# Gate and up projections as seven products per 2x2 block of tiles, with the weights cast on ScalarE in half-size pieces

## The diff under test

Two chunks of gate (or of up) and two halves of the 1024 tokens form a 2x2 block, and the model dimension is split in two as well. Each of the 44 rounds (even ones gate, odd ones up) computes one such block by seven products of eight matmuls, 128x128 by 128x512, where the kernel before uses eight such products. The left factors are fixed sums of transposed activations, built once in `xc` while the second layer norm runs. The right factors are four weight blocks, cast by ScalarE, and five sums or differences of them, made by VectorE (`blend`); these are whole numbers of at most 256 and are exact in bf16. The seven products are combined by ScalarE and VectorE into four 128x512 tiles; two products are accumulated in PSUM on top of another. Silu and the gated product then run on 128x512 tiles. Weights come in 512 KB pieces in four staging buffers, the down projection's too; those are still cast by VectorE. The down projection's loop is the same but for its pieces of half size and the order of its PSUM banks.

```diff
-STG = 3
-RING = 6
-AHEAD = 4
+STG = 4
+RING = 12
+AHEAD = 8
+SLOTS = 11
+PIECES = 4 * NH
...
+    m.xc = [at("xc%d" % i, [128, 8, 512], BF16, 80 + 8 * i) for i in range(7)]
+    m.stg = [at("stg%d" % i, [128, 1024], I32, 168 + 4 * i) for i in range(STG)]
+    m.b12 = at("b12", [128, 1024], BF16, 184)
+    m.b21 = at("b21", [128, 1024], BF16, 186)
+    m.wc = [at("wc%d" % i, [128, 1024], BF16, 188 + 2 * i if i < 2 else 156 + 2 * i if i < 6 else 180 + 2 * i if i < 10 else 64)
+            for i in range(SLOTS)]
...
+BLOCKS = ((1, 1), (0, 1), (0, 0), (1, 0))
+B22, B12, B11, B21 = range(4)
+M5, M3, M1, M2, M4, M6, M7 = range(7)
+NM = NH
+OUT = {"c12": (0, 1), "c21": (1, 0), "c22": (1, 1), "c11": (0, 0)}
+BANKS_Y = (4, 5, 6, 7, 2, 3, 0, 1)
+def piece_cast(s, n):
+    return s.act if n < PIECES else s.dve
+def slot(m, i, r):
+    return m.wc[(7 * i + r) % SLOTS]
+def product_bank(m, i, r):
+    return m.ps_m[(5 * i + {M6: M3, M7: M1}.get(r, r)) % 8]
...
-    def gate_up(hc, which, nt):
-        g = 2 * hc + which
-        pp = (m.ps_up if which else m.ps_gate)[hc % 2]
-        for c in range(16):
-            i = t.matmul(pp[:, nt * 512:(nt + 1) * 512], m.ring[g % RING][:, c * 128:(c + 1) * 128],
-                         m.h2T[:, c:c + 1, nt * 512:(nt + 1) * 512], start=(c == 0), stop=(c == 15))
-        return i
-    t.wait_ge(*s.dve.at("h2T", 3))
-    t.wait_ge(*s.act.at("h2T", 3))
+    def product(i, r):
+        if r in (M5, M2):
+            t.wait_ge(*s.act.at("cast", 4 * i + (B22 if r == M5 else B11)))
+        else:
+            t.wait_ge(*s.dve.at("mix", i, r))
+        n = 5 * i + r - 8
+        if r == M6:
+            t.wait_ge(*s.dve.at("c12", i))
+        elif r == M7:
+            t.wait_ge(*s.dve.at("c22 part", i))
+        elif n >= 0:
+            if n % 5 == M5:
+                t.wait_ge(*s.act.at("c5", n // 5))
+            elif n % 5 == M3:
+                t.wait_ge(*s.dve.at("c22", n // 5))
+            elif n % 5 == M1:
+                t.wait_ge(*s.dve.at("c11", n // 5))
+            elif n % 5 == M2:
+                t.wait_ge(*s.act.at("c2", n // 5))
+            else:
+                t.wait_ge(*s.dve.at("c21", n // 5))
+        fresh = r not in (M6, M7)
+        for c in range(8):
+            j = t.matmul(product_bank(m, i, r)[:, :], slot(m, i, r)[:, c * 128:(c + 1) * 128], m.xc[r][:, c, :],
+                         start=(fresh and c == 0), stop=(c == 7), skip_group_check=not fresh)
+        j.then_inc(*pe.up("m", i, r))
     t.wait_ge(*s.dve.at("x1", 7, 3))
-    for which in range(2):
-        t.wait_ge(*s.dve.at("cast", which))
-        gate_up(0, which, 0)
+    t.wait_ge(*s.dve.at("tok sum", 3))
+    product(0, M5)
+    product(0, M3)
     turn(7)
-    t.wait_ge(*s.dve.at("h2T", 7))
-    t.wait_ge(*s.act.at("h2T", 7))
-    for hc in range(NH):
-        for which in range(2):
-            g = 2 * hc + which
-            if hc:
-                t.wait_ge(*s.dve.at("cast", g))
-            if hc >= 2:
-                t.wait_ge(*(s.dve.at("act", hc - 2) if which else s.act.at("silu", hc - 2)))
-            for nt in range(1 if hc == 0 else 0, 2):
-                i = gate_up(hc, which, nt)
-            i.then_inc(*pe.up("gate up", hc, which))
-            pe.also("used", g)
+    t.wait_ge(*s.dve.at("cross sum", 7))
+    product(0, M1)
+    t.wait_ge(*s.dve.at("left read", 7))
+    product(0, M2)
+    t.wait_ge(*s.act.at("right", 7))
+    product(0, M4)
+    product(0, M6)
+    t.wait_ge(*s.dve.at("cross less", 7))
+    product(0, M7)
+    for i in range(1, NM):
+        product(i, M5)
+        product(i, M3)
+        product(i, M1)
+        product(i, M2)
+        product(i, M4)
+        product(i, M6)
+        product(i, M7)
...
+    def left_first(tt):
+        half, cols = tt // 4, slice(tt % 4 * 128, (tt % 4 + 1) * 128)
+        turned, x11 = m.ps_t2[:, 0:8, :], m.xc[M3][:, :, cols]
+        v.wait_ge(*s.pe.at("h2 turned", tt, 0))
+        if half == 0:
+            v.tensor_copy(x11, turned).then_inc(*dve.up("left read", tt))
+        else:
+            v.tensor_sub(m.xc[M6][:, :, cols], turned, x11).then_inc(*dve.up("left less", tt))
+    def left_rest(tt):
+        half, cols = tt // 4, slice(tt % 4 * 128, (tt % 4 + 1) * 128)
+        turned = m.ps_t2[:, 0:8, :]
+        x11, x22, less = m.xc[M3][:, :, cols], m.xc[M4][:, :, cols], m.xc[M7][:, :, cols]
+        v.wait_ge(*s.act.at("right", tt))
+        if half == 0:
+            v.wait_ge(*dve.at("left read", tt))
+            v.tensor_add(m.xc[M5][:, :, cols], x11, less).then_inc(*dve.up("tok sum", tt))
+            return
+        v.tensor_add(m.xc[M1][:, :, cols], x11, x22).then_inc(*dve.up("cross sum", tt))
+        v.tensor_add(m.xc[M2][:, :, cols], turned, x22).then_inc(*dve.up("left read", tt))
+        v.tensor_sub(less, less, x22).then_inc(*dve.up("cross less", tt))
+    def blend(i, r):
+        if i >= NM:
+            return
+        b11, b22 = slot(m, i, M2), slot(m, i, M5)
+        x, y, op, casts = {M3: (m.b12, b22, ALU.subtract, (B22, B12)), M1: (b11, b22, ALU.add, (B22, B11)),
+                           M4: (m.b21, b11, ALU.subtract, (B11, B21)), M6: (b11, m.b12, ALU.add, (B12, B11)),
+                           M7: (m.b21, b22, ALU.add, (B22, B21))}[r]
+        v.wait_ge(*s.act.at("cast", 4 * i + casts[1]))
+        n = 7 * i + r - SLOTS
+        if n >= 0:
+            v.wait_ge(*s.pe.at("m", n // 7, n % 7))
+        elif r >= 2:
+            v.wait_ge(*s.pe.at("o", 7, 3))
+            if r >= 6 or i:
+                v.wait_ge(*s.pe.at("h2 turned", 7, 1))
+        v.tensor_tensor(slot(m, i, r)[:, :], x[:, :], y[:, :], op).then_inc(*dve.up("mix", i, r))
+    def gated(i, which, c):
+        if i % 2 == 0:
+            return
+        a, b = OUT[which]
+        hc = i // 2 * 2 + b
+        after()
+        v.wait_ge(*s.act.at("silu", i - 1, which))
+        v.scalar_tensor_tensor(m.act[hc][:, a * 512:(a + 1) * 512], c[:, :], m.sup_c[:, hc:hc + 1],
+                               m.gate[:, b, a * 512:(a + 1) * 512], ALU.mult, ALU.mult).then_inc(*dve.up("act", i, which))
...
-    for hc in range(NH):
-        for g in (2 * hc + AHEAD, 2 * hc + AHEAD + 1):
-            cast(g)
-        v.wait_ge(*s.pe.at("gate up", hc, 1))
-        v.wait_ge(*s.act.at("silu", hc))
-        v.scalar_tensor_tensor(m.act[hc][:, :], m.ps_up[hc % 2][:, :], m.sup_c[:, hc:hc + 1], m.gate[hc % 2][:, :],
-                               ALU.mult, ALU.mult).then_inc(*dve.up("act", hc))
+        if tt:
+            left_rest(tt - 1)
+        if tt == 4:
+            blend(0, M3)
+    left_first(7)
+    blend(0, M1)
+    left_rest(7)
+    blend(0, M4)
+    blend(0, M6)
+    blend(0, M7)
+    for i in range(NM):
+        c5 = m.c5[i % 2]
+        v.wait_ge(*s.pe.at("m", i, M3))
+        v.wait_ge(*s.act.at("c5", i))
+        if i >= 2 and i % 2:
+            v.wait_ge(*s.act.at("silu", i - 1, "c12"))
+        v.tensor_add(m.c3[:, :], product_bank(m, i, M3)[:, :], c5[:, :]).then_inc(*dve.up("c12", i))
+        blend(i + 1, M3)
+        blend(i + 1, M1)
+        if i == NM - 1:
+            cast(PIECES)
+            cast(PIECES + 1)
+        gated(i, "c12", m.c3)
+        v.wait_ge(*s.act.at("c2", i))
+        if i % 2:
+            v.wait_ge(*s.act.at("silu", i - 1, "c22"))
+        v.tensor_sub(m.c1[:, :], product_bank(m, i, M1)[:, :], m.c2[:, :]).then_inc(*dve.up("c22 part", i))
+        blend(i + 1, M4)
+        if i == NM - 1:
+            cast(PIECES + 2)
+            cast(PIECES + 3)
+        v.wait_ge(*s.pe.at("m", i, M4))
+        v.tensor_sub(c5[:, :], product_bank(m, i, M4)[:, :], c5[:, :]).then_inc(*dve.up("c11 part", i))
+        v.tensor_add(m.c2[:, :], product_bank(m, i, M4)[:, :], m.c2[:, :]).then_inc(*dve.up("c21", i))
+        gated(i, "c21", m.c2)
+        blend(i + 1, M6)
+        if i == NM - 1:
+            cast(PIECES + 4)
+            cast(PIECES + 5)
+        v.wait_ge(*s.pe.at("m", i, M6))
+        v.wait_ge(*dve.at("c22 part", i))
+        v.tensor_add(m.c1[:, :], product_bank(m, i, M6)[:, :], m.c1[:, :]).then_inc(*dve.up("c22", i))
+        gated(i, "c22", m.c1)
+        blend(i + 1, M7)
+        v.wait_ge(*s.pe.at("m", i, M7))
+        v.wait_ge(*dve.at("c11 part", i))
+        v.tensor_add(c5[:, :], product_bank(m, i, M7)[:, :], c5[:, :]).then_inc(*dve.up("c11", i))
+        gated(i, "c11", c5)
+    cast(PIECES + 6)
+    cast(PIECES + 7)
...
+    def right(tt):
         a.wait_ge(*s.pe.at("h2 turned", tt, 1))
-        a.activation(m.h2T[:, 8:16, tt * 128:(tt + 1) * 128], m.ps_t2[:, 8:16, :], AF.Copy).then_inc(*act.up("h2T", tt))
+        out = m.xc[M7] if tt < 4 else m.xc[M4]
+        a.activation(out[:, :, tt % 4 * 128:(tt % 4 + 1) * 128], m.ps_t2[:, 8:16, :], AF.Copy).then_inc(*act.up("right", tt))
+    def cast(i, j):
+        if i >= NM:
+            return
+        n = 4 * i + j
+        a.wait_ge(*s.stg_in[n % STG].at(n))
+        if j == B12:
+            out = m.b12
+            if i:
```

(213 more changed lines are left out.)

4 lines of the change are left out of this document (removed).

## The computation

```python
def _qlinear(x, wq, scale):
    W = (wq.astype(jnp.float32) - ZERO_POINT) * scale[:, None]   # ZERO_POINT 128, wq in 0..255
    return jnp.einsum('bsd,hd->bsh', x, W)
def _L0_ffn_ref(x, wq_gate, s_gate, wq_up, s_up, wq_down, s_down):
    gate = jax.nn.silu(_qlinear(x, wq_gate, s_gate))             # DIM 2048 -> HID 5632
    up = _qlinear(x, wq_up, s_up)
    return _qlinear(gate * up, wq_down, s_down)                  # HID 5632 -> DIM 2048
x = x + _L0_attn_ref(_layernorm(x), ...)
x = x + _L0_ffn_ref(_layernorm(x), ...)
```

## Where the time went without the edit

| | us |
|---|---|
| time, median of 3 runs | 1795.45 (1795.34 to 1797.06) |
| profiled execution: span of its slowest core | 1793.9 |
| PE busy | 1660.3 (93%) |
| PE weight loads busy (beside the matmuls) | 785.5 (44%) |
| DVE busy | 682.5 (38%) |
| ACT busy | 449.0 (25%) |
| gate and up stage, first to last matmul (from the chain) | 865.3 to 1475.4 |
| down stage | 1475.4 to 1793.9 |

### One profiled run, no edit

The page is one execution under the profiler, slowest core; times in us unless marked ns, Lnnn a source line. Parts: engine busy times, 40 slices in busy tenths (PEclk is TensorE's granted clock), DMA queues, the critical chain, the costliest instruction groups (busy, mean ns, idle before and its releaser), DMA issues.

```text
span 1793.9 us, 24220 instructions; the slowest of 8 cores (1786.2 to 1793.9 us)
## 1 busy us (share of the span) xinstructions
PE 1660.3 (93%) x8487; PEld 785.5 (44%) x8648; DVE 682.5 (38%) x936; ACT 449.0 (25%) x753; POOL 230.3 (13%) x448
## 2 busy tenths in 40 slices
PE   1679999989999999799999999999999999999996
PEld 1445544434444444344444444444444444444443
DVE  5555437354555554354322222222222221414322
ACT  2544426645555556222200000000000000000000
POOL 1000003144444443100000000000000000202101
PEclk9889999999999999899999999999999999999998
DMA  8742042101121112445544434443444345757542
GB/s 209 165 118 71 1 72 35 24 13 17 21 37 25 25 25 48 106 188 194 205 149 171 149 141 148 171 151 141 144 172 153 141 144 185 217 182 248 176 140 71
DMA packets 34980, 214.92 MB, mean 120 GB/s; under 512 B 5296, under 2 KB 5296, under 8 KB 13232
## 3 DMA queue, kind: packets, MB, share of 16 engines
q1 hardware_dynamic: 23840, 164.33, 25.7%
q0 software_dynamic: 11024, 49.03, 12.5%
HBM read 219.34 MB, written 16.78 MB: 132 GB/s over the span
## 4 chain that ended last, share of the span: by engine, by line
PE 85%; DVE 4%; issue 4%; ACT 3%; DMA 1%; POOL 1%; DVEq 0%; ACTq 0%; POOLq 0%; SPq 0%
PE ps_up__57 L1199 8%; PE ps_gate__56 L1199 8%; PE ps_gate__58 L1199 8%; PE ps_up__59 L1199 8%; PE ps_cx__45 L696 3%; PE ps_f__48 L624 3%; PE ps_sm__47 L697 2%; PE ps_v__28 L523 2%; PE ps_cq__30 L487 2%; PE ps_kv__27 L473 1%; PE ps_y__61 L1253 1%; PE ps_y__63 L1253 1%; PE ps_y__65 L1253 1%; PE ps_y__67 L1253 1%; PE ps_y__66 L1253 1%
## 5 line engine op out<-in xcount | busy, mean ns | idle before, releaser
L1272 DVE TENSOR_SCALAR ring<-stg 128x2048 bf16<-128x2048 int32 x132 | 156.6, 1219 | 166.2 <-PE ps_y__67 L1253 131.8
L1199 PE MATMUL ps_gate__56<-h2T,ring 128*128 128x512 bf16 x688 | 154.5, 379 | 2.4 <-ACT h2T L1332 1.3
L1199 PE MATMUL ps_up__57<-h2T,ring 128*128 128x512 bf16 x691 | 154.9, 379 | 0.7
L1199 PE MATMUL ps_up__59<-h2T,ring 128*128 128x512 bf16 x690 | 154.6, 379 | 0.7
L1199 PE MATMUL ps_gate__58<-h2T,ring 128*128 128x512 bf16 x690 | 154.6, 379 | 0.7
L1148 POOL DMA_DIRECT2D y<-y x28 | 16.6, 593 | 868.5 <-DVE y L1319 868.2
L1302 DVE SCALAR_TENSOR_TENSOR act<-ps_up__59,sup_c__7,gate 128x1024 bf16<-128x1024 f32 x22 | 28.2, 1284 | 225.8 <-PE ps_up__59 L1199 225.8
L1302 DVE SCALAR_TENSOR_TENSOR act<-ps_up__57,sup_c__7,gate 128x1024 bf16<-128x1024 f32 x22 | 28.2, 1284 | 221.4 <-PE ps_up__57 L1199 221.4
L429 POOL TENSOR_TENSOR p<-p,mask__3 128x64 bf16<-128x64 bf16 x256 | 83.9, 333 | 200.0 <-ACT p L1094 193.9
L1199 PEld LDWEIGHTS ps_gate__56<-h2T,ring 128*128 128x128 bf16 x704 | 68.8, 98 | 84.3 <-issue 1.7
L1199 PEld LDWEIGHTS ps_up__59<-h2T,ring 128*128 128x128 bf16 x704 | 69.0, 98 | 83.0
(11 more groups left out here) (299 smaller groups left out, 2650.1 us busy)
## 6 DMA issues: line engine op xcount, KB each, us to landing
stg<-wg SPq DMA_DIRECT2D x44, 1024.0 KB, 7.1
stg<-wu SPq DMA_DIRECT2D x44, 1024.0 KB, 4.9
stg<-wd SPq DMA_DIRECT2D x44, 1024.0 KB, 5.5
x<-x_oth SPq DMA_DIRECT2D x8, 1024.0 KB, 14.3
x<-x_own SPq DMA_DIRECT2D x8, 1024.0 KB, 5.8
wo_sb<-w_o POOLq DMA_DIRECT2D x16, 512.0 KB, 5.3
x1t<-x_own SPq DMA_DIRECT2D x8, 1024.0 KB, 5.8
x_scr<-x1t POOLq DMA_DIRECT2D x8, 1024.0 KB, 4.3
```

What stands on the lines that cost most here:

```text
L1199: i = t.matmul(pp[:, nt * 512:(nt + 1) * 512], m.ring[g % RING][:, c * 128:(c + 1) * 128], m.h2T[:, c:c + 1, nt * 512:(nt + 1) * 512], sta ...
L1272: v.tensor_scalar(m.ring[i % RING][:, :], m.stg[i % STG][:, :], -128.0, None, ALU.add).then_inc(*dve.up("cast", i))
```

## Forecast, written ahead of the run

The prediction took TensorE to bound the gate and up stage: 1795.4 us, less 76 us of matmuls, plus 4 us at the seam, gives 1723 us, 8 in 10 within 1715 to 1744.

## Timing with the edit

The kernel now needs 3.9% less time.

| | before | after |
|---|---|---|
| time in us | 1795.53, median of five | 1725.72 and 1726.43 |
| ratio, 95% interval | | 0.961 (0.9592 to 0.9628) |
| profiled execution: span of its slowest core, us | 1793.9 | 1724.9 |
| PE busy, us | 1660.3 | 1597.0 |
| DVE busy, us | 682.5 | 916.9 |

Three of the five runs of the changed kernel, and some runs of the other kernels, were disturbed (one die at a lower granted clock, the changed kernel at 1788.46 to 1975.35 us) and are left out of every median and ratio. The two others have a mean of 1726.1 us: the kernel is 69 us faster, beside a forecast of 1723 us in all.

A forecast was written before the change was run, and what follows sets the result against it.

The forecast's parts named there:

- The saving, 76 us: Gate and up stage: TensorE's matmuls fall from 2816 to 2464 at 0.216 us each, from 608 to 532 us.
- The extra work fits in a round: Gate and up rounds of 12.1 us: VectorE needs 8.7 to 11.6 us and ScalarE about 7 us, so both fit.
- it fits, narrowly at the upper price: Gate and up rounds: with bf16 sums at 1.22 us each, VectorE's 11.6 us still fit in 12.1 us.
- forecast of no waits in the steady state: Gate and up stage: product order leaves TensorE 3.5 to 5 us between a bank's end and next use, so no waits.
- The aside that dearer sums would give about 1747 us: Gate and up stage: dearer sums alone stretch a round to 12.6 us, giving about 1747 us; no chance of its own.
- The seam, forecast 4 us: Start of the gate and up stage: copy, sums and mixes for the last transposed tile cost 4 us, once.
- The tail: Down projection: it keeps its matmuls and only takes its weights in halves; no change in time was counted.

## Afterwards

### Why the prediction was right

The main cause of the 69 us is that TensorE, which sets the pace of the gate and up stage, has 352 matmuls less to do. With an eighth product put back in every round, and all else of the change kept, the stage grows from 540.6 to 616.5 us. That is 75.9 us, 44 times 1.73, and the kernel takes 1803.3 us, a little more than the 1795 of the kernel before. The casts on ScalarE, the pieces of half size and the smaller tiles, taken together, therefore give nothing by themselves. The seven products of a round are called M5, M3, M1, M2, M4, M6 and M7 below, in the order in which TensorE takes them, as in the diff.

**The saving, 76 us.** The prediction took 2816 - 2464 matmuls at 0.216 us each. In the trace of the changed kernel eight matmuls take 1.73 us in every round, PE is busy 200.00 of 200 us, and the granted clock is 1.00. This term held: putting the product back cost 75.9 us.

**The extra work fits in a round.** VectorE is busy 138.85 of 200 us, 8.4 us of a 12.1 us round, just under the forecast of 8.7 to 11.6; operations that follow one another overlap (those of 0.68 us start 0.60 us apart). The sums of bf16 blocks take 686 ns, near the lower bound of 0.64 to 1.22 us. ScalarE is busy 6.3 us per round where about 7 were forecast.

The Trainium skill ("VectorE: DVE Perf Modes", the perf-mode tier table) gives bf16 tensor_tensor from SBUF twice the rate of float32. The trace agrees: 1024 elements of bf16 take 686 ns and 512 of float32, also from SBUF, take 692.

**Where it was wrong: "it fits, narrowly at the upper price".** The forecast held that sums at 1.22 us each would still fit, 11.6 us of VectorE in a round of 12.1. With the sums made by a dearer operation, at 1218 ns, the kernel took 1752.7 us, 26.6 us more, although VectorE was busy only 86% of the time. The step compared a sum of busy times with the round and left out that VectorE and ScalarE wait for each other in the order of their queues. In the trace with dearer sums ScalarE copies M5 of an odd round only behind the last Silu of the even round, which waits for VectorE's last sum; VectorE then stands idle, in the round looked at 1.8 us for that copy and 1.2 us for the next cast, and the sum that frees M1's bank for M7 (which is added up on top of it) comes about 1 us late, once in two rounds. This is read from the trace; no run took the waits away. In the changed kernel itself the same sum ends 1.7 us before M7 starts. So the forecast of no waits in the steady state held, but with cheap sums, and not because of the order of the products alone. The aside that dearer sums would give about 1747 us was near, in part by luck: it reckoned with a round of 12.6 us, and the rounds took 12.7 in the mean, but VectorE's busy time was 11.0 us of that and the waits made up the rest.

**The seam, forecast 4 us, measured 6.5.** From the last w_o matmul to the first of the down projection, before takes 611.31 us with 609.7 of matmul and transpose time at the full clock; after takes 541.76 with 533.7 (1.78 for two transposed tiles, and 2464 x 0.2159). So 1.6 us were lost before and 8.1 are lost after. The transposes of the last tile now wait 2.96 us for the sums of the tile before it, and M1 waits 2.17 us for the copy and the sum of the last tile. That is 3.9 us more than the one gap of 1.25 us before, close to the forecast 4 us, but partly by luck: the forecast named the work on the last tile, where the gap grew by 0.9 us, and not the wait before the transposes, which is the larger. The rest is the clock. Behind the two gaps, with one transposed tile between them, M1's eight matmuls took 3.57 us and M2's 2.33 where 1.73 is usual; from 874 to 878 us the granted clock was 0.50, the lower level, 1.2 of 2.4 GHz. The prediction had no term for this, some 2.4 us.

The Trainium skill ("TensorE: Matmul & The Clock Gate", Part 1) says that the throttled clock is the default and that activity releases it. The trace agrees: with 16 useless matmuls in the first gap and one product moved into the second, gaps of 1.24 and 0.45 us were left, and the same products ran at 1.73 us, with a granted clock of 1.00.

**What the slow products really cost.** They show 2.4 us in the chain of waits, but giving them back did not bring 2.4 us. With the gaps filled the kernel took 1726.0 us, as before that edit, because the first M7 then waited 1.58 us for a sum on VectorE. That sum needs ScalarE's copy of M2, and the copy stood behind three casts, a table load of 1.28 us, a Silu and a fourth cast. With the copy put ahead of the table load as well, M7 came without a gap, 2.3 us sooner than in the changed kernel, and the kernel took 1724.0 us. The traces show these steps; the intervals of the ratios (0.9587 to 0.9628 over the three kernels) overlap, so the times alone don't.

**The tail.** The forecast left the down projection as it was: until the chain leaves PE it takes 297.0 us in both. The tail behind it is 1.8 us longer in the profiled execution, where the chain of waits goes through a transfer of 7.50 us and not one of 5.50, and the part before the stage is 1.2 us shorter; no run here shows a cause for either.

### What to carry to other kernels

Where an engine runs back to back, an algorithm that needs fewer of its instructions saves their time, as long as the extra work of the other engines fits in the shorter round. That their busy times add up to less than the round is not enough: follow the order of each queue and see where the engines wait for each other. At the seam to such a stage, check what work is ready while the new operands are prepared: gaps cost their own length and can cost the clock after them, as here. A stall taken out can uncover the next one close behind it, so follow the chain one wait further before you price it.

### What the runs showed that was not expected

- On VectorE the scalar_tensor_tensor of 128x1024 bf16 blocks takes 1218 ns, where the tensor_tensor of the same blocks takes 686.
- Pieces of half the size did not all land sooner: 5.5, 7.6 and 6.1 us (median, for gate, up and down weights) for 512 KB, where 1 MB took 7.1, 4.9 and 5.5. In the down projection VectorE's casts wait for them, and the ring of cast tiles ahead of TensorE hides it, as the equal 297.0 us show. All of the waits of the kernel after from 1395 us on that name this transfer are in one line (us in total, times, longest):

```profile
DVE ring L1336 <- DMA stg<-wd: 80.6, 43, 8.6
```
